# Layer 0 attention: nine two-bank max units and value products of one key block

## The diff under test

The nine new units each fill both banks of a slot with 512 columns per head; three of them hold two pieces of the max pass side by side, each with its own matmuls, mask matmuls and reduce, and one signal at the end of the unit. Before, each of the twelve pieces, of 128 to 512 columns, was a unit of its own. The max units come in a new order. A mix step multiplies one key block in place of two. attention_plan prices the new units as the sum of their pieces, and works out the order of steps anew.

```diff
--- before.py
+++ after.py
@@ -43,7 +43,7 @@
 UT = HID // P
 STACK = 64
 HSLOT0, NE0 = 6, 9
-MIX_PIECES = 2
+MIX_PIECES = 1
 QK_ROWS = 3 * DH0
 STACK_ROWS = QK_ROWS + 2
 SCALE0 = DH0 ** -0.5
@@ -508,8 +508,8 @@
     LAG, BACK, WAIT, TURN = 250, 250, 60, 120
     NEAR = 2500
     LOAD = 107
-    pe_max = [2 * LOAD + (114 if diagonal else 0) + WAIT for w, diagonal in max_units]
-    dve_max = [2 * w / 0.96 + 70 for w, _ in max_units]
+    pe_max = [sum(2 * LOAD + (114 if diagonal else 0) for w, diagonal in unit) + WAIT for unit in max_units]
+    dve_max = [sum(2 * w / 0.96 + 70 for w, _ in unit) for unit in max_units]
     pe_exp = [sum(2 * LOAD + 114 * (queries(j, c)[0] == j * P) for j, c in unit) + WAIT for unit in exp_units]
     act_exp = 2 * (CH / 1.2 + 130)
     place = {piece: n for n, unit in enumerate(exp_units) for piece in unit}
@@ -637,7 +637,8 @@
     NPR = H0 // 2
     NB = len(q_buf)
     HSLOT = HSLOT0
-    MAX_UNITS = [(i, c) for i in range(NT) for c in range(len(score_chunks(i)))]
+    MAX_UNITS = [[(0, 0), (2, 0)], [(1, 0), (5, 1)], [(3, 0)], [(4, 0)], [(4, 1), (6, 1)], [(5, 0)], [(6, 0)], [(7, 0)],
+                 [(7, 1)]]
     RING = len(MAX_UNITS) + 1
     EXP_UNITS = [[(0, 0)], [(1, 0), (3, 0)], [(2, 0), (6, 1)], [(0, 1)], [(1, 1)], [(2, 1)], [(3, 1)], [(4, 1)],
                  [(5, 1), (7, 1)]]
@@ -676,8 +677,8 @@
     down_done, down_copied, down_scaled, x_added = (
         sem(n) for n in ("down_done", "down_copied", "down_scaled", "x_added"))
 
-    MAX_FORMS = [(score_chunks(i)[c][1], score_chunks(i)[c][0] + score_chunks(i)[c][1] == (i + 1) * P)
-                 for i, c in MAX_UNITS]
+    MAX_FORMS = [[(score_chunks(i)[c][1], score_chunks(i)[c][0] + score_chunks(i)[c][1] == (i + 1) * P)
+                  for i, c in unit] for unit in MAX_UNITS]
     PE_STEPS, ACT_STEPS, DVE_STEPS = attention_plan(NPR, MAX_FORMS, EXP_UNITS, queries, HSLOT, (1.8, 1.3))
 
 
@@ -773,12 +774,14 @@
             for name, at in DVE_STEPS:
                 if name == "max":
                     p, n = at
-                    i, c = MAX_UNITS[n]
-                    w, first = score_chunks(i)[c][1], S_BANK + slot_of(p, n)
-
+                    first, col = S_BANK + slot_of(p, n), 0
                     dve.wait_ge(scored, p * (RING - 1) + n + 1)
-                    nc.vector.tensor_reduce(maxes[:, p % 2, c, :, i], bank[:, first:first + 2, 0:w], AX_X, ALU.max,
-                                            negate=True).then_inc(maxed, 1)
+                    for i, c in MAX_UNITS[n]:
+                        w = score_chunks(i)[c][1]
+                        last = nc.vector.tensor_reduce(maxes[:, p % 2, c, :, i], bank[:, first:first + 2, col:col + w],
+                                                       AX_X, ALU.max, negate=True)
+                        col += w
+                    last.then_inc(maxed, 1)
                     if n == RING - 2:
                         dve.wait_ge(maxed, p * RING + RING - 1)
                         nc.vector.tensor_tensor(maxes[:, p % 2, 0, :, TPC:NT], maxes[:, p % 2, 0, :, TPC:NT],
@@ -840,22 +843,25 @@
                 if name == "max":
                     p, n = at
                     q, k = q_buf[p % NB], k_buf[p % NB]
-                    i, c = MAX_UNITS[n]
-                    low, w = score_chunks(i)[c]
 
                     if n == 0:
                         pe.wait_ge(pair_in[p % NB], (p // NB + 1) * PAIR_LOADS)
                     if p * RING + n >= 2:
                         pe.wait_ge(maxed, p * RING + n - 1)
-                    diagonal = low + w == (i + 1) * P
-                    for h in range(2):
-                        out = bank[:, S_BANK + slot_of(p, n) + h, 0:w]
-                        last = nc.tensor.matmul(out, q[rows(h), i * P:(i + 1) * P], k[rows(h), low:low + w], start=True,
-                                                stop=not diagonal)
-                    if diagonal:
-                        masked([bank[:, S_BANK + slot_of(p, n) + h, w - P:w] for h in range(2)], False, scored)
-                    else:
-                        last.then_inc(scored, 1)
+                    col = 0
+                    for m, (i, c) in enumerate(MAX_UNITS[n]):
+                        low, w = score_chunks(i)[c]
+                        diagonal, final = low + w == (i + 1) * P, m == len(MAX_UNITS[n]) - 1
+                        for h in range(2):
+                            out = bank[:, S_BANK + slot_of(p, n) + h, col:col + w]
+                            last = nc.tensor.matmul(out, q[rows(h), i * P:(i + 1) * P], k[rows(h), low:low + w],
+                                                    start=True, stop=not diagonal)
+                        col += w
+                        if diagonal:
+                            masked([bank[:, S_BANK + slot_of(p, n) + h, col - P:col] for h in range(2)], False,
+                                   scored if final else None)
+                        elif final:
+                            last.then_inc(scored, 1)
                 elif name == "join":
 
                     if at == 0:
```

## The program it belongs to

```python
scores = jnp.einsum('bhqd,bhkd->bhqk', Qr, Kr) * DH ** (-0.5)
scores = jnp.where(causal, jnp.finfo(scores.dtype).min, scores)
pattern = jax.nn.softmax(scores, axis=-1)
heads = jnp.einsum('bhqk,bhkd->bqhd', pattern, Vh).reshape(b, t, d)
return heads @ Wo.T
...
x = L0_attn_X
xn = _layernorm(x, axis=-1)
x = x + _L0_attn_ref(xn, ...) + _L0_ffn_ref(xn, ...)
xn = _layernorm(x, axis=-1)
x = x + _L1_attn_ref(xn, ...) + _L1_ffn_ref(xn, ...)
```

## Baseline

| | us |
|---|---|
| median of 3 runs | 477.9 |
| lowest run | 476.73 |
| profiled execution, its own time | 477.01 |
| profiled execution, span of the slowest core | 475.0 |
| spans of the eight cores | 466.3 to 475.0 |
| TensorE matmul busy | 403.5 |
| VectorE busy | 292.1 |
| ScalarE busy | 188.1 |

### Profiler output for the unedited kernel

One profiled execution on the slowest core, in us unless ns is written; L12 is line 12 of the kernel. 1 busy time (PEld: TensorE's weight loads), 2 busy tenths in 40 slices (PEclk: granted clock), 3 DMA queues, 4 the chain that ended last, 5 costly groups with the idle time before them and its releaser, 6 DMA issues. The chain is left out here.

```text
span 475.0 us, 6709 instructions; the slowest of 8 cores (466.3 to 475.0 us)
## 1 busy us (share of the span) xinstructions
PE 403.5 (85%) x2576; PEld 276.7 (58%) x2576; DVE 292.1 (62%) x567; ACT 188.1 (40%) x341; POOL 58.7 (12%) x48
## 2 busy tenths in 40 slices
PE   0779729899998887997897965687999999999996
PEld 0569628766445435444455754454768777667764
DVE  3779935575775647655016878996973883522532
ACT  1346601264654536546522451353236236322121
POOL 0345004500000000000001044240300310000000
PEclk9998959955997989797699995998999999999999
DMA  7916422101111021100002932122122012400372
GB/s 204 317 48 191 160 76 96 45 1 53 34 57 49 31 65 24 49 3 3 0 1 87 345 122 72 57 67 66 39 74 90 0 44 90 140 26 0 107 262 74
DMA packets 13022, 38.82 MB, mean 82 GB/s; under 512 B 2656, under 2 KB 4448, under 8 KB 12704
## 3 DMA queue, kind: packets, MB, share of 16 engines
q1 hardware_dynamic: 12992, 38.41, 25.1%
HBM read 33.82 MB, written 4.59 MB: 81 GB/s over the span
## 5 line engine op out<-in xcount | busy, mean ns | idle before, releaser
L780 DVE TENSOR_REDUCE b_maxes<-bank 128x2 f32<-128x1024 f32 (+2 forms) x96 | 88.5, 953 | 53.6 <-PE bank L835 38.6
L760 ACT ACTIVATE work<-bank 128x512 f32<-128x512 f32 x140 | 75.6, 597 | 68.7 <-PE bank L835 49.1
L1720 PE MATMUL bank<-xT_hi,spare 128*128 128x512 f32 x128 | 44.2, 413 | 10.0 <-DVE work L1564 9.5
L924 PE MATMUL bank<-work,v_all 128*32 128x512 f32 (+3 forms) x372 | 42.3, 571 | 0.3 <-DVE heads L811 0.3
L905 PE MATMUL bank<-xT_hi,xT_lo 50*128 50x512 f32 (+3 forms) x120 | 32.2, 466 | 8.6 <-DMA xT_hi<-b_shift_lo 5.7
L1720 PEld LDWEIGHTS bank<-xT_hi,spare 128*128 128x128 f32 x128 | 25.0, 195 | 16.4 <-issue 10.2
L853 PE MATMUL bank<-xT_lo,xT_hi 50*128 50x512 f32 (+3 forms) x120 | 31.4, 479 | 0.6 <-DVE b_maxes L780 0.4
L905 PEld LDWEIGHTS bank<-xT_hi,xT_lo 50*128 50x128 f32 x120 | 17.0, 215 | 23.2 <-ACT work L760 8.9
L1681 POOL TENSOR_TENSOR spare<-wk_raw,spare 128x1024 fp32r<-128x1024 f32 x4 | 9.4, 2361 | 167.3 <-ACT spare L1435 167.3
L835 PE MATMUL bank<-ident_bf,mask_bf 64*128 64x128 bf16 x256 | 28.4, 259 | 0.0
L1471 ACT COPY heads<-bank 128x512 f32<-128x512 f32 x16 | 9.4, 585 | 45.8 <-PE bank L1798 45.8
(11 more groups left out here) (188 smaller groups left out, 798.4 us busy)
## 6 DMA issues: line engine op xcount, KB each, us to landing
work<-in_gu SPq DMA_DIRECT2D x8, 768.0 KB, 4.5
work<-in_down SPq DMA_DIRECT2D x8, 384.0 KB, 3.4
wk_raw<-in_w_k SPq DMA_DIRECT2D x4, 512.0 KB, 8.2
work<-in_w_q SPq DMA_DIRECT2D x4, 512.0 KB, 9.1
work<-in_w_v SPq DMA_DIRECT2D x4, 512.0 KB, 3.5
work<-in_w_o SPq DMA_DIRECT2D x4, 512.0 KB, 3.8
xT_hi<-q_stack SPq DMA_DIRECT2D x10, 136.0 KB
xT_lo<-k_stack SPq DMA_DIRECT2D x10, 136.0 KB
```

Source lines behind the costliest of these rows:

```text
L760: nc.scalar.activation(probs(head, n), bank[:, E_BANK + t % 3, :], ACT.Exp, scale=SCALE0).then_inc(exped, 1)
L780: nc.vector.tensor_reduce(maxes[:, p % 2, c, :, i], bank[:, first:first + 2, 0:w], AX_X, ALU.max, negate=True).then_inc(maxed, 1)
L924: last = nc.tensor.matmul(bank[32 * h:32 * h + 32, O_BANK, first - c * CH:end - c * CH], v_all[:, j, g * GH + h, :], src, start=(j == 0), ...
L1720: last = nc.tensor.matmul(place(step, part), a[:, k, rows], b[:, k, cols], start=(k == 0 and n == 0), stop=(k == KT - 1 and n == 2))
```

## Expected

The prediction took TensorE to bound layer 0's attention, with only idle time able to shrink: waits of 0.6, 1.9 and 0.4 us, together 2.9 us, off 477.9 us gave 475.0 us, range 469.0 to 480.5.

## On the chip

Run time went up by 3.4%.

The changed kernel takes 495.32 us (median) against 477.31 us: ratio 1.0341, 95% interval 1.0253 to 1.043. It is slower by 3.4%, where 475.0 us was forecast. Medians here are over all runs, ratios leave disturbed ones out, so a median can lie apart from its ratio.

What follows compares the result with a forecast made beforehand.

Steps and rivals of the forecast that it cites:

- TensorE bounds the stage: Attention of layer 0, about 66 to 250 us: TensorE busy 125.55 of 140 us from 110 to 250 us.
- TensorE's work stays, and only its idle time can shrink: Layer 0 attention: no matmul, mask matmul or reduce removed, so only 14.45 us idle of the 140 us can shrink.
- the clock set aside as a few microseconds either way: Layer 0 attention: granted clock, 0.74 to 0.95, can move the time a few microseconds either way with the work order.
- 0.6 us for the reduce: TensorE's waits at the max handoff in layer 0 attention; the forecast took the 0.6 us whole as gain.
- a gain of 2.9 us: TensorE's waits in layer 0 attention: 0.6 us for the reduce, 1.9 us for shift-row DMAs, 0.4 us for exps.
- a quarter: Shift-row DMA waits in layer 0 attention: 1.9 us of 7.7 us gained, as shorter value products fill part.
- a tenth: TensorE's waits for the exps in layer 0 attention: 0.4 us of 4.4 us gained.
- way to the other side: Eight pairs each wait 2.0 us for shift rows, 16 us against 7.7 us: 485.6 us; slower by over 2%: 0.04.

## Review

### Why the prediction was wrong

The main cause of the measured outcome: in the new order the first max of a pair of heads comes to TensorE before the query and key rows of the pair have landed, TensorE stands still for up to 5.3 us at a time, and its granted clock falls to 0.5 for 3.4 us in the shortest case and 41.0 us in the longest. On the eight cores together that followed 28 of the 30 such waits of 1.0 us or more. With the same order and loads that land in time (each load of 34 rows split in one of 32 and one of 2 rows) the kernel is at 0.9668 of the kernel before, in place of 1.0341: the two together are a swing of 6.7% of the time. Of the 19.7 us that the slowest core of the profiled execution lost, 20.6 us are slower matmuls and -0.9 us are idle time; in the mean of the eight cores it is 12.1 us of 14.5 us. The idle total hardly moved because the new waits took the place of old ones: the waits for the loads came to 10.9 us a core, those for the shift rows and the exps fell from 11.6 to 1.8 us.

- The prediction said that TensorE bounds the stage and that its work doesn't change. The work is the same (2,576 matmuls, 96 reduces), but its time isn't: 403.5 us of matmuls became 424.1 us. The step that failed is "TensorE's work stays, and only its idle time can shrink", with the clock set aside as a few microseconds either way. The clock was the largest term, and it was against the kernel. The kernel before already showed the price: behind a wait of 1.8 us for the shift rows its clock was 0.51 for the 7 us from 148 to 155 us, so that wait cost more than its length.
- The prediction took the waits of the kernel before (0.6 us for the reduce, 4.4 us for the exps, 7.7 us for the shift rows) as the list of what can be waited for, and summed a gain of 2.9 us from them. Those waits did shrink, by more than forecast: shift rows from 7.7 to 0.9 us where a quarter was taken, exps from 4.4 to 0.5 us where a tenth was taken. With the quick, split loads, where only these are left, the kernel takes 3.3% less time than before, and the same split on the kernel before gives nothing (0.9987). So this term, 2.9 us, was mis-sized: cleared of the new wait, the order is worth about 15 us (3.2% of 477.31 us, from 0.9668 / 0.9987), and in the profiled executions it shows half as less idle time (8.3 us) and half as faster matmuls (8.3 us).
- What was missed is a transfer that no wait showed. On one core that was followed, the load of the sixth pair of heads had 16.0 us from its issue to its first use before, and took about 14 us; it had landed barely in time. The new order gave it 9.4 us. The plan that fixes the order counts 4.5 us for a load, so it saw no harm. With 13 us in its place, and no other edit (the order of steps moves with it), the loss went from 3.4% to 1.0%.
- The prediction's way to the other side named waits of 2.0 us for the shift rows of each of eight pairs, and 485.6 us. It had the kind right, an order that asks too soon for something that comes by DMA, but the wrong DMA, and it had no term for the clock: an extra 21.5 us of idle time from another cause brought 31.3 us of slower matmuls on top, when the first max of pairs 3 to 7 was made to wait for the shift rows of the pair before on top of the quick loads.
- Both parts of the change bring the wait about: the single-block mix alone took the kernel to 1.0187 (interval 1.0077 to 1.0297, so poorly sized) with 5.3 us of waits for loads, the nine units alone to 1.0412 with 11.9 us. With quick loads both together are faster than before, so packing and finer mix steps bring no loss once the loads land in time.

That fewer and equal units let the plan run the max pass ahead is read from the two orders and timelines; no run varied the plan's limit on how far ahead it may go.

How long the low clock lasts does not follow from the length of the standstill, and why stays open. In the changed kernel waits of 4.0 to 5.3 us came with 13.7 to 17.1 us at 0.5. The longest stretches, 30.7 to 41.0 us, came behind waits of 1.2 to 2.1 us, on four of the eight cores. On another core a wait of 1.4 us at the same place was followed by 14.5 us at full clock. The clock also falls without one long wait: with the quick loads it fell to 0.50 at 206.4 us, behind 6.4 us in which TensorE was busy 4.66 us and no single wait was over 0.9 us.

### What to carry to other kernels

When a change alters an order that was fixed by estimated durations, list the transfers and how much room each had between landing and first use, not only the waits that show; a transfer with no wait may be on the edge, and the estimates in the planner are worth holding against the trace. On TensorE a standstill of even 1 to 2 us should be priced with the slow stretch that can follow it. Before giving up a reordering that comes out slower, look for one late input: here splitting the loads of 34 rows turned 3.4% slower into 3.3% faster.

### What the runs showed of the hardware

- Four loads of 34 rows of 4 KB in flight together go at about 50 GB/s, with 0.13 of the 16 DMA engines busy; with each split in 32 and 2 rows, the loads of a pair reach 128 GB/s with 0.45 busy. A pair's operands (about 800 KB) landed 14 us from the first issue in the one case and within about 7 us in the other (143.80 us to before 151 us), though four more DMAs are issued.
- The granted clock fell to 0.50 behind a standstill of 2.0 us (from 188 us on one core of the changed kernel) and within one of 4.8 us (from 161.6 us on another). Behind the first it stayed there for 36 us, with TensorE busy 12.00 of 12.00 us three times in a row. The Trainium skill, "TensorE: Matmul & The Clock Gate", section "Part 1: The HAM clock gate", says that the throttled state is the default and that activity releases it. The fall behind idle time agrees with the trace (1.00 to 0.50). The release came only after those 36 us of a busy TensorE, so for the way back the measurement decides.
- Not every standstill of this length is followed by the low clock: in the kernel before TensorE stood idle from 253.5 to 255.3 us and from 259.0 to 260.4 us, and its clock stayed at 1.00 to 270 us.
